# GpSimd's program written by groups, and plain reads of the expert outputs into two buffers

### Which function is being tuned?

```python
x = x + tanh(g_xattn[0]) * L0_xattn(layernorm(x), ctx)   # 16 heads, 120 context rows
x = x + tanh(g_ffn[0])   * L0_ffn(layernorm(x))          # 8 experts, the top 2 of each token
x = x + tanh(g_xattn[1]) * L1_xattn(layernorm(x), ctx)   # one head of width 128
x = x + tanh(g_ffn[1])   * L1_ffn(layernorm(x))          # 128 -> 512 -> 128, gelu

# L0_ffn, for token t
top_v, top_i = top_k(logits, 2)
rw = softmax(top_v)
out[t] = sum over the two experts e of rw[e] * (w2[e] @ gelu(w1[e] @ x[t] + b1[e]) + b2[e])
```

### What does the change do?

The accumulating reads (`compute_op=ALU.add`, straight into x) become plain reads into a new buffer pair `y_top`; VectorE adds first `y_second`, then `y_top` to x. GpSimd no longer follows the plan's steps: its program is written group by group. The four second reads of group g+1, with the waits for the stored tiles and for the free buffer ahead of them, come first; then the attention root of group g; then the four first reads of group g+1, with the MLP root of group g-1 in their middle.

```diff
--- before.py
+++ after.py
@@ -1339,7 +1339,7 @@
         hid_lo = [sb(f"hid_lo{i}", [P, TILE], F32R) for i in range(AHEAD)]
         yT = [sb(f"yT{i}", [P, TILE]) for i in range(2)]
         yo = [sb(f"yo{i}", [P, GB, DIM]) for i in range(2)]
-        y2 = [sb(f"y_second{i}", [P, GB, DIM]) for i in range(2)]
+        y1, y2 = ([sb(f"{n}{i}", [P, GB, DIM]) for i in range(2)] for n in ("y_top", "y_second"))
 
         b_fc, b_row = sb("b_fc", [P, FCH]), sb("b_row", [1, GTOK])
         b_hi, b_lo = sb("b_row_hi", [1, GTOK], F32R), sb("b_row_lo", [1, GTOK], F32R)
@@ -1697,9 +1697,10 @@
                         dve.wait_ge(a_added, g + 1)
                         statistics(g, m_stats, m_mv, m_var)
                     for g in PLAN.groups(PLAN.stat, s):
-                        dve.wait_ge(y_first[g], 16 * GB)
                         dve.wait_ge(y_second[g], 16 * GB)
                         own(nc.vector.tensor_tensor(x[:, batches(g), :], x[:, batches(g), :], y2[g % 2][:, :, :], ALU.add))
+                        dve.wait_ge(y_first[g], 16 * GB)
+                        own(nc.vector.tensor_tensor(x[:, batches(g), :], x[:, batches(g), :], y1[g % 2][:, :, :], ALU.add))
                         statistics(g, a_stats, a_mv, a_var)
                     for g in PLAN.groups(PLAN.norm, s):
                         dve.wait_ge(a_root, g + 1)
@@ -1727,17 +1728,18 @@
                     op.then_inc(p_own2, 1)
                     pool.wait_ge(p_own2, taken.next(p_own2))
 
+                def stored_and_free(g):
+
+                    for i in range(2):
+                        pool.wait_ge(y_stored[i], 16 * ((tiles_before(g) + 1 - i) // 2))
+                    if g > 1:
+                        pool.wait_ge(a_var, g - 1)
+
                 def gather(g, n, b):
 
-                    if n == 0 and b == 0:
-                        for i in range(2):
-                            pool.wait_ge(y_stored[i], 16 * ((tiles_before(g) + 1 - i) // 2))
-                        if g > 1:
-                            pool.wait_ge(a_var, g - 1)
                     rows = bass.IndirectOffsetOnAxis(ap=kept.slot_of[:, g, n * GB + b:n * GB + b + 1], axis=0)
                     if n == 0:
-                        nc.gpsimd.indirect_dma_start(x[:, g * GB + b, :], None, ys_dram[:, :], rows, compute_op=ALU.add)\
-                          .then_inc(y_first[g], 16)
+                        nc.gpsimd.indirect_dma_start(y1[g % 2][:, b, :], None, ys_dram[:, :], rows).then_inc(y_first[g], 16)
                     else:
                         nc.gpsimd.indirect_dma_start(y2[g % 2][:, b, :], None, ys_dram[:, :], rows).then_inc(y_second[g], 16)
 
@@ -1751,16 +1753,31 @@
                 pool.wait_ge(most_ok, 1)
                 nc.gpsimd.partition_all_reduce(most_all[:, :], most[:, :], P, bass.bass_isa.ReduceOp.max).then_inc(all_ok, 1)
 
-                for s in range(PLAN.POSITIONS):
-                    for g in PLAN.groups(PLAN.out, s):
-                        root(g, m_mv, m_veps, m_rstd, m_var, m_root)
-                    for g in PLAN.groups(PLAN.stat, s):
-                        root(g, a_mv, a_veps, a_rstd, a_var, a_root)
-                    for g in range(GROUPS):
-                        if PLAN.gather[g] <= s < PLAN.gather[g] + GB:
-                            for i in range(2):
-                                k = 2 * (s - PLAN.gather[g]) + i
-                                gather(g, k // GB, k % GB)
+                def gather_second(g):
+                    stored_and_free(g)
+                    for b in range(GB):
+                        gather(g, 1, b)
+
+                def attention_root(g):
+                    root(g, a_mv, a_veps, a_rstd, a_var, a_root)
+
+                def mlp_root(g):
+                    root(g, m_mv, m_veps, m_rstd, m_var, m_root)
+
+                gather_second(0)
+                for b in range(GB):
+                    gather(0, 0, b)
+                for g in range(GROUPS):
+                    ahead = g + 1 < GROUPS
+                    if ahead:
+                        gather_second(g + 1)
+                    attention_root(g)
+                    for b in range(GB):
+                        if b == GB // 2 and g:
+                            mlp_root(g - 1)
+                        if ahead:
+                            gather(g + 1, 0, b)
+                mlp_root(GROUPS - 1)
 
             @block.sync
             def _(sp):
```

### What did one profiled run look like?

One profiled execution on the slowest core, in us unless ns is written; L12 is line 12 of the kernel. 1 busy time (PEld: TensorE's weight loads), 2 busy tenths in 40 slices (PEclk: granted clock), 3 DMA queues, 4 the chain that ended last, 5 costly groups with the idle time before them and its releaser, 6 DMA issues. The chain is left out here.

```text
span 864.4 us, 13977 instructions
## 1 busy us (share of the span) xinstructions
PE 780.4 (90%) x4413; PEld 651.6 (75%) x4413; DVE 623.6 (72%) x1888; ACT 527.6 (61%) x952; POOL 408.1 (47%) x639
## 2 busy tenths in 40 slices
PE   5979999999999999999999997879997879797986
PEld 4769888888888888888888886758776667676754
DVE  3678989889888889898898883148786654666542
ACT  0756666766666666667666654357675756566561
POOL 0025355757566556656565563300025545663630
PEclk9999999999999999999999997579999979899999
DMA  7623014224224233242242003477677545421220
GB/s 179 185 63 113 28 43 139 82 61 138 82 94 118 76 101 108 68 140 82 57 142 72 33 34 82 127 274 254 228 231 233 153 142 171 110 48 32 50 55 26
DMA packets 47457, 96.27 MB, mean 111 GB/s; under 512 B 13828, under 2 KB 29767, under 8 KB 42471
## 3 DMA queue, kind: packets, MB, share of 16 engines
q1 hardware_dynamic: 39511, 86.88, 32.8%
q0 software_dynamic: 7680, 8.43, 4.3%
q10 hardware_dynamic: 192, 0.06, 0.0%
HBM read 73.51 MB, written 46.52 MB: 139 GB/s over the span
## 5 line engine op out<-in xcount | busy, mean ns | idle before, releaser
L1060 POOL TENSOR_TENSOR prob<-expd,inv 128x464 f32<-128x464 f32 (+1 forms) x256 | 144.7, 585 | 167.5 <-DVE inv L860 156.5
L607 PEld LDWEIGHTS acc<-vals,probT 120*128 120x128 f32 x1024 | 134.1, 191 | 7.4 <-issue 0.9
L607 PE MATMUL acc<-vals,probT 120*128 120x128 f32 x1024 | 135.2, 275 | 0.7 <-issue 0.7
L775 ACT ACTIVATE vals<-val_ps 116x512 f32<-116x512 f32 x128 | 76.4, 597 | 83.1 <-PE val_ps L555 83.0
L850 DVE TENSOR_TENSOR keys_lo<-key_ps,keys_hi 128x464 fp32r<-128x464 f32 x123 | 78.0, 634 | 38.6 <-ACT keys_hi L791 32.9
L797 ACT ACTIVATE expd<-shifted 128x480 f32<-128x480 f32 x128 | 77.0, 602 | 31.7 <-DVE shifted L870 31.7
L870 DVE TENSOR_TENSOR shifted<-score_ps,top 128x464 f32<-128x464 f32 (+1 forms) x256 | 92.4, 403 | 4.3
L1598 DVE TENSOR_TENSOR hid_lo<-hid,hid_hi 128x512 fp32r<-128x512 f32 x92 | 63.4, 691 | 43.0 <-ACT hid_hi L1537 41.1
L562 PE MATMUL probT_ps<-ident,prob 128*120 128x128 f32 x512 | 79.9, 278 | 16.2 <-POOL prob L1060 14.9
L857 DVE TENSOR_REDUCE total<-expd 128x4 f32<-128x464 f32 (+1 forms) x256 | 89.8, 392 | 4.6 <-ACT expd L797 3.3
L1535 ACT ACTIVATE hid<-hid_ps,w 128x512 f32<-128x512 f32 x92 | 63.3, 689 | 48.6 <-PE hid_ps L1431 45.2
(11 more groups left out here) (334 smaller groups left out, 1777.9 us busy)
## 6 DMA issues: line engine op xcount, KB each, us to landing
w<-expert_rows SPq DMA_DIRECT2D x23, 1026.5 KB, 5.8
slot_outputs<-in_x SPq DMA_DIRECT2D x96, 211.0 KB
expert_rows<-expert_split SPq DMA_DIRECT2D x16, 512.0 KB, 3.7
xs<-slot_rows SPq DMA_DIRECT2D x23, 258.0 KB, 2.7
slot_outputs<-yo SPq DMA_DIRECT2D x23, 256.0 KB, 2.1
slot_rows<-in_x SPq DMA_DIRECT2D x15, 258.0 KB, 3.4
vals<-vipa_scratch SPq DMA_DIRECT2D x128, 8.0 KB
expert_in<-in_w1T SPq DMA_DIRECT2D x8, 256.0 KB, 2.7
```

Of the source, the lines that this page charges most:

```text
L607: mm = nc.tensor.matmul(acc[:, b * DIM:(b + 1) * DIM], probT[:, h * TOK:(h + 1) * TOK], vals[s % 2][:, h * DIM:(h + 1) * DIM], start=(s == ...
L775: nc.scalar.activation(vals[u % 2][0:ORG, :], val_ps[0:ORG, :], ACT.Copy).then_inc(vals_ready, 1)
L1060: op = nc.gpsimd.tensor_tensor(out, part, bcast(inv[:, u % 2, seg, :], n), ALU.mult)
```

### What were the times without the change?

| | before |
|---|---|
| median of 3 runs | 867.65 us |
| the profiled execution | 866.15 us, span 864.4 us |
| TensorE (PE) busy | 780.4 us, 90% |
| VectorE (DVE) busy | 623.6 us, 72% |
| ScalarE (ACT) busy | 527.6 us, 61% |
| GpSimd (POOL) busy | 408.1 us, 47% |
| accumulating indirect reads (L1739) | 32, 53.3 us in all, 1666 ns each |
| granted TensorE clock, mean | 0.952 |

### Did it help?

Slower: a run takes 3.1% more time than it did.

The kernel became slower: 892.35 us (median of 4 runs, 889.85 to 892.87) against 866.66 us (median of 4 runs, 860.25 to 868.31). The ratio is 1.031, 95% interval 1.027 to 1.035, or about +26 us. The profiled execution has a span of 888.1 us, against 864.4 before.

The account below looks back on a forecast made before the run. TensorE, VectorE and ScalarE pass tiles in fixed orders, so VectorE's waits soon stop TensorE. Terms -2 + 2 + 4.5 + 6 + 2 = +12.5, less some 3, gave +9.5 us on 867.65: 877 us, range 866 to 886.

Parts of the forecast that it names:

- Shorter reads, -2 us: GpSimd's plain reads save about 2.5 us per group, but only group 0 has it on the path: -2 us.
- one more addition per group, +2 us: On VectorE, one added 0.68 us addition per group, half of them perhaps on the path: +2 us.
- In the earlier groups the needed tile is stored well before the root, and nothing is lost: Groups before 5: second reads placed ahead of the attention root on GpSimd cost nothing, as their tile is stored early.
- The attention root of group 5, behind the store of tile 20, +4.5 us: Store, four reads and root end at 791.0 us, where VectorE's normalisation started at 786.36; TensorE waits for it: +4.5 us.
- Of 9.5 us some 6 stay: Group 6's attention root, behind tile 22's store, ends at 822.1 against 812.65 us; other TensorE work fills some: +6 us.
- The late MLP roots, +2 us: At the end, group 6's MLP root comes after group 7's attention root, one root and its wait more: +2 us.
- Less some 3 us that later idle time takes back: Later idle time of TensorE recovers some 3 us of the summed +12.5 us, leaving +9.5 us.

### Why the direction of the prediction was right and its size was not

The main cause of the 26 us is the order of GpSimd's program: the small reciprocal roots that VectorE needs for its normalisations stand behind indirect reads, and for the late groups behind the store that these reads need. With the accumulating reads as before and the new order alone the kernel took 890.75 us; with the plain reads and the old order it took 863.71 us; with the new program, but all attention roots and the two late MLP roots put ahead of the reads, 862.97 us. The kernel before took 866.66 us beside the change and 865.12 to 866.25 us beside these. The prediction named this cause and forecast slower, but +9.5 us instead of +26.

- **Shorter reads, -2 us; one more addition per group, +2 us: the sum held, within the noise.** A first read fell from 1.56 to 0.95 us (medians) where the reads alone were changed, and that kernel took 863.71 us against 866.25, no difference clear of noise. In the changed kernel group 0's last addition came 1.6 us earlier.
- **"In the earlier groups the needed tile is stored well before the root, and nothing is lost": failed.** The tile for group 1's reads was stored 3.4 us before group 0's statistics were ready, but it is not only the store that counts: the first root is more than its two small operations. Ahead of GpSimd's first ordinary arithmetic behind the maximum over partitions stands a reconfiguration, and the arithmetic starts some 7 to 9 us after it. A wait of 3.12 us for the store and four reads of group 1 now precede it: it moved from 655.7 to 662.3 us, and group 0's normalisation lost 5.1 us against the last addition ahead of it. With a tiny operation put directly behind the maximum, so that this time passes where GpSimd is idle, the kernel took 884.43 instead of 892.35 us (ratio to before 1.025 instead of 1.031), and VectorE's wait fell from 6.80 to 0.67 us. In the trace of the kernel before this was to be seen, as 8.69 us of idle time of GpSimd, "issue", ahead of the first root.
- **The attention root of group 5, behind the store of tile 20, +4.5 us: right.** VectorE waited 3.56 us for it and started 4.4 us later, with the second addition (0.7 us) among it. The step from tile 20 to 22 is 6.0 us; the other 1.5 lie further on, where TensorE's granted clock was 0.81 and before 1.00. That part is no matter of this root: three of the four kernels in which the root was in time have it too.
- **"Of 9.5 us some 6 stay" for the attention root of group 6, behind the store of tile 22: failed.** The wait itself was forecast well, 9.16 us. But little of it was hidden: the transposes of that group are next in TensorE's own order, and nothing that stands behind them ran in the gap. TensorE stood idle for 7.64 us, and then ran at a granted clock of 0.56 instead of 1.00 for some 8 us. The stretch lost 11.0 us, which is 7.8 of delay and 3.2 at the lower clock. The clock was in no term of the sum.
- **The late MLP roots, +2 us: about right for the one that was counted, but not for the clock behind it.** The MLP root of group 6, now behind the attention root of group 7, made VectorE wait 2.83 us. In the kernel with the order alone this stretch lost 1.7 us, at a granted clock of 1.00; in the changed kernel it lost 3.7, with 0.7 for the second addition and 1.3 at a clock of 0.57. The MLP root of group 5 was overlooked. In the changed kernel its lateness is hidden behind the attention root of group 6; with the attention roots put first (873.69 us) it comes out as a wait of 3.83 us. Moving both MLP roots ahead took the kernel from there to 862.97 us.
- **"Less some 3 us that later idle time takes back": too hopeful.** Behind group 0's loss 1.8 us were taken back up to tile 20; behind the late losses, which this term was meant for, 0.2 us in the last 25 us.

So two terms were missing, the reconfiguration ahead of the first root (5.1 us at its place) and the lower clock behind TensorE's gaps (3.2 and 1.3 us), and one was too small, group 6's delay (7.8 instead of 6 us).

The gains don't add up in the usual way. With the attention roots put right alone, 19 of 26 us went, and 10.7 were still to be had from the MLP roots, which in the changed kernel seemed to cost only 3.7: two late results on one in-order engine hide each other.

### What carries over to other kernels?

In an in-order engine's program a small operation that others need should stand ahead of any wait for something late, even if that makes the large operations start a little later; here a store wait and four reads in front of a root of 1.3 us made VectorE wait 9.2 us for it. When such a delay stops TensorE, count the idle time and then the matmuls behind it at the lower clock; and after mending one late result look again, since another may have been hidden behind it. Idle time that the profile puts down to "issue" ahead of an engine's first operation of a kind may be a reconfiguration, and what is placed in front of it moves it: here by 6.6 us, of which 4.9 reached the root. A tiny operation of that kind in an idle stretch took it off the path.

### What did the runs show of the hardware?

- From the reconfiguration of GpSimd (MODIFY_POOL_CONFIG in the trace) to the start of the first ordinary arithmetic behind a maximum over partitions it took 8.6 us in the kernel before, 6.9 after the change and 7.6 where it was moved to a stretch with nothing else on GpSimd; the other five kernels lie between 7.0 and 9.1. The indirect reads between the maximum and that arithmetic ran without it. The Trainium skill, "GPSIMD Engine Reference", section "Instruction dispatch", states that the first call of a freshly loaded kernel pays a load of approximately 6 us with no visible instruction for it; these runs agree in kind and show 1 to 3 us more.
- An accumulating indirect read into SBUF took 1.56 us on GpSimd and 3.7 us to land in the kernel before; a plain one of the same rows took 0.95 and 2.7 us where the reads alone were changed (medians of 32).
- A gap of 7.64 us on TensorE was followed by 8 us at a granted clock of 0.56, where the same work had 1.00 in the kernel before, and this cost 3.2 us.
